# Feed-forward operations placed one by one between attention steps, and a last batch in row tiles

**Profiler page.** How to read it: one execution, slowest core, us unless ns; L and a number is a source line. 1 busy time by engine, 2 the same in 40 slices (tenths; PEclk the granted TensorE clock), 3 DMA queues, 4 the chain that set the end, 5 groups by cost and what they waited for, 6 DMA issues and landing times.

```text
span 664.1 us, 10040 instructions
## 1 busy us (share of the span) xinstructions
PE 504.9 (76%) x3018; PEld 372.1 (56%) x3018; DVE 460.8 (69%) x1264; ACT 351.3 (53%) x778; POOL 278.0 (42%) x261
## 2 busy tenths in 40 slices
PE   5934877767697488779789999979799798986312
PEld 3311222222277356557579999868688687975202
DVE  3267999999869468668446756946688396736635
ACT  2474555546168222122456666588546875697142
POOL 3106777878110455330148368425763132322000
PEclk9975999989989699999989999999899899998856
DMA  6906400000003499992322013100320000000000
GB/s 172 219 13 250 139 0 0 0 0 33 8 32 136 125 283 301 286 240 75 129 71 74 9 34 68 30 0 15 65 56 12 1 1 16 3 1 0 17 0 16
DMA packets 43800, 48.60 MB, mean 73 GB/s; under 512 B 5628, under 2 KB 40038, under 8 KB 43494
## 3 DMA queue, kind: packets, MB, share of 16 engines
q1 hardware_dynamic: 39910, 36.46, 19.4%
q0 software_dynamic: 3840, 11.54, 7.5%
HBM read 41.43 MB, written 6.56 MB: 72 GB/s over the span
## 4 chain that ended last, share of the span: by engine, by line
PE 31%; DVE 24%; issue 20%; ACT 11%; DMA 7%; POOL 6%; DVEq 1%; SPq 1%; another core or an unknown queue 0%; POOLq 0%; ACTq 0%
DVE hst L1418 7%; DMA wdn<-in_L_ffn_wd 5%; PE ps L1259 5%; PE ps L1202 4%; PE ps L1204 4%; PE ps L1203 4%; PE ps L905 3%; PE ps L1248 2%; ACT pr L790 2%; DVE hc L1427 2%; PE ps L1292 1%; PE ps L1311 1%; DVE ebuf L1554 1%; POOL G L555 1%; ACT L790 1%
## 5 line engine op out<-in xcount | busy, mean ns | idle before, releaser
L571 POOL TENSOR_TENSOR pn<-pr,pinv 128x512 f32<-128x512 f32 x64 | 66.6, 1041 | 116.4 <-DVE pinv L1776 106.8
L956 PE MATMUL ps<-hc,ident 128*128 128x512 f32 x128 | 74.4, 669 | 30.2 <-DVE hc L1427 28.7
L474 POOL TENSOR_TENSOR dbu<-du,brow 128x512 f32<-128x512 f32 x64 | 80.5, 1268 | 24.9 <-DVE hst L1418 18.5
L1418 DVE TENSOR_TENSOR_SCAN hst<-ps,dbu 128x512 f32<-128x512 f32 x64 | 77.8, 1217 | 4.3 <-ACT ps L652 4.3
L1259 PE MATMUL ps<-pT,cS 128*128 128x256 f32 x256 | 67.3, 385 | 14.7 <-DVE oT L1743 10.0
L790 ACT ACTIVATE pr<-ebuf,smin 128x256 f32<-128x256 f32 x128 | 63.8, 501 | 17.5 <-DVE smin L1767 15.7
L652 ACT ACTIVATE ps<-dtv,amat 128x510 f32<-128x510 f32 x64 | 44.1, 690 | 51.7 <-DVE hst L1418 51.5
L533 POOL DMA_INDIRECT G<-token_rows,idx_x x32 | 39.9, 1246 | 65.9 <-DVE ebuf L1634 31.5
L956 PEld LDWEIGHTS ps<-hc,ident 128*128 128x128 f32 x128 | 20.6, 199 | 70.6 <-DVE hc L1427 67.7
L555 POOL DMA_INDIRECT G<-expert_out,idx_g x48 | 51.7, 1076 | 11.3 <-issue 11.2
L1259 PEld LDWEIGHTS ps<-pT,cS 128*128 128x128 f32 x256 | 44.3, 191 | 20.1 <-ACT pT L798 10.3
(11 more groups left out here) (285 smaller groups left out, 1349.4 us busy)
## 6 DMA issues: line engine op xcount, KB each, us to landing
wgu<-in_L_ffn_wg SPq DMA_DIRECT2D x15, 384.0 KB
wgu<-in_L_ffn_wu SPq DMA_DIRECT2D x15, 384.0 KB
wdn<-in_L_ffn_wd SPq DMA_DIRECT2D x15, 384.0 KB
expert_out<-xn SPq DMA_DIRECT2D x16, 256.0 KB
wq<-in_L_xattn_Wq SPq DMA_DIRECT2D x1, 2048.0 KB, 9.8
wo<-in_L_xattn_Wo SPq DMA_DIRECT2D x1, 2048.0 KB, 15.4
wo<-in_L_ffn_w SPq DMA_DIRECT2D x2, 1024.0 KB, 7.2
x<-in_x SPq DMA_DIRECT2D x1, 1024.0 KB, 6.6
```

The costliest lines, as they stand in the source:

```text
L474: nc.gpsimd.tensor_tensor(dbu[:, j, :], du[:, j % 2, 512 * hb:512 * hb + 512], brow[:, j // 2, :], ALU.mult).then_inc(pool_dbu, 1)
L571: nc.gpsimd.tensor_tensor(pn[:, h % 2], pr[:, h % 2], pinv[:, h % 2, :].unsqueeze(2).to_broadcast([P, 2, L]), ALU.mult)\
L956: pe.matmul(bank(2 + j % 2), ident[:], hc[:, j % 2, :], start=(isinstance(m, int) and m + k == 0), stop=(isinstance(m, int) and m + k == N ...
L1418: V.tensor_tensor_scan(hst[:, j, :], bank(j % 2), dbu[:, j, :], 0.0, ALU.mult, ALU.add)\
```

**Old kernel.**

- median of 3 runs: 664.36 us (663.21 to 667.98)
- profiled execution, its own time: 666.0 us
- its span: 664.1 us
- mean granted TensorE clock: 0.919 of full
- TensorE matmul busy: 504.9 us (76%)
- VectorE busy: 460.8 us (69%)
- ScalarE busy: 351.3 us (53%)
- GpSimd busy: 278.0 us (42%)

**Task.**

```python
x = x + tanh(g_xattn[1]) * xattn(layernorm(x), ctx, mask)   # 16 heads of 128, 8 key/value heads
x = x + tanh(g_ffn[1])   * ffn(layernorm(x))

def ffn(x):                                   # per batch 256 rows, inner = 1024
    h = silu(bitlinear158(x, w1, b1))         # rms_norm, 8-bit rounding of rows, ternary weights
    h = gelu(h, approximate=False)
    h = layer_norm(h, ln_g, ln_b)             # over the 1024
    return bitlinear158(h, w2, b2)
```

**Patch.** The values of the heads alternate between banks 3 and 5 (before: bank 5); turned probabilities are all in bank 4 (before: banks 3 and 4). The next batch's turned normalised rows go to bank 2 instead of bank 0, and `xnT3`, `cT` and `cS` get two buffers. Gathers, sums of experts and feed-forward pieces are called one by one at new slots, on either side of `o_low` and `q_low` on VectorE and of `o_high`, `q_high` and `exps` on ScalarE, with a schedule of its own for batch `B - 2`. The last batch's feed-forward is written as `tail_*` functions by 128-row tile `k` and half `n` of the inner width, ahead of the finish of batch `B - 2`.

```diff
-                A(pT[:, h % 2]..., bank(3 + h % 2), ACT.Copy).then_inc(pT_ready, 1)
+                A(pT[:, h % 2]..., bank(4), ACT.Copy).then_inc(pT_ready, 1)
...
-                A(oT[0][:, h % 2], bank(5)[:, 0:L], ACT.Copy).then_inc(o_hi, 1)
+                A(oT[0][:, h % 2], bank(3 + 2 * (h % 2))[:, 0:L], ACT.Copy).then_inc(o_hi, 1)
...
             def turn_p(b, h):
-                wait_count(pe, pT_ready, i - 1)
+                wait_count(pe, pT_ready, i)
...
             def values(b, h):
-                wait_count(pe, o_ready, i)
+                wait_count(pe, o_ready, i - 1)
...
# turn_xn3: bank 0 -> bank 2; waits for q_ready(16 b) -> for f_h(2 (b - 1)) if b > 1
# GpSimd, gathers of batch b + 1: h < 8, two each -> 3, 2, 1, 2, 2, 0, 3, 3 at h = 0..7
# ScalarE, slot loop
+                for f, at in feeds(slot):          # between turned_p and o_high
+                    if at == (12 if f < B - 2 else 10):
+                        silu(f, 1)
+                    if at == 12 and f == B - 2:
+                        gelu(f, 0)
+                        gelu(f, 1)
+                    if at == 18 and f < B - 2:
+                        squares(f, 1)
+                    if at == (22 if f < B - 2 else 20):
+                        turned_hidden(f, 1)
...
+                for f, at in feeds(slot):          # behind exps
+                    if at == (11 if f < B - 2 else 9):
+                        silu(f, 0)
+                    if at == 13 and f < B - 2:
+                        gelu(f, 0)
+                        gelu(f, 1)
+                    if at == 15 and f < B - 2:
+                        deviations(f, 0)
...
-                    if at == 11:
-                        for k in range(2):
-                            silu(f, k)
-                    if at == 13:
-                        for k in range(2):
-                            gelu(f, k)
-                    if at == 14:
-                        deviations(f)
-                    if at in (16, 17):
-                        squares(f, at - 16)
-                    if at == 19:
-                        for k in range(2):
-                            turned_hidden(f, k)
# VectorE, slot loop: add_choices, add_experts, centred, normal_hidden, largest
# and scale_round called singly, ahead of o_low or behind q_low
+                    if at == (16 if f < B - 2 else 14):
+                        centred(f, 0)
+                    if at == (17 if f < B - 2 else 15):
+                        normal_hidden(f, 0)
+                    if at == (18 if f < B - 2 else 16):
+                        largest(f, 0)
+                    if at == (19 if f < B - 2 else 17):
+                        scaled(f)
...
+                    if at == (22 if f < B - 2 else 27):
                         finish(f)
+                if slot == NH * B + 7:
+                    tail_stats(0)
+                    tail_stats(1)
+                if slot == NH * B + 8:
+                    tail_norm(0)
+                if slot == NH * B + 10:
+                    tail_norm(1)
+                if slot == NH * B + 11:
+                    tail_round(0)
+            tail_round(1)
+            for k, n: tail_hidden(k, n)
+            tail_parts(0); tail_parts(1); tail_variance(0); tail_middle()
+            tail_centred(0); tail_normal(0); tail_variance(1); tail_centred(1); tail_normal(1)
+            tail_largest(0); tail_mean_square(0); tail_largest(1); tail_mean_square(1)
+            tail_scaled(0); tail_rounded(0, 0); tail_rounded(0, 1)
+            tail_scaled(1); tail_rounded(1, 0); tail_rounded(1, 1)
+            tail_finish(0); tail_finish(1)
# TensorE, behind its slot loop
+            tail_turn_in(0); tail_into(0); tail_turn_in(1); tail_into(1)
+            tail_turn_hidden(0, 0); tail_turn_hidden(0, 1); tail_out(0)
+            tail_turn_hidden(1, 0); tail_turn_hidden(1, 1); tail_out(1)
...
+            def tail_into(k):
+                for n in range(2):
+                    for j in range(2):
+                        last = pe.matmul(bank((7 - 5 * n, 3 + n)[k]), xqT[:, H * k + P * j:H * k + P * j + P],
+                                         w1T[:, j, 512 * n:512 * n + 512], start=(j == 0), stop=(j == 1))
+                    last.then_inc(f_h_done, 1)
...
+            def tail_parts(n):                     # VectorE: mean and variance of tile 0
+                step(V.bn_stats(stats[:, 4 + n, :], hbuf[:, 0, 512 * n:512 * n + 512]))
...
+            def tail_rounded(k, n):                # ScalarE: second half of the rounding
+                A(hq[:, FI * k + 512 * n:FI * k + 512 * n + 512], hbuf[:, k, 512 * n:512 * n + 512], ACT.Copy,
+                  bias=-MAGIC).then_inc(f_hq, 1)
```

More of the change, by code:

```diff
@@ L244, in build_program @@
         yb = flat_b[:, 11 * H:13 * H].rearrange("p (a n) -> p a n", a=2)
+        xnT3 = [sb(f"xnT3_{k}", [P, 2, 2, L], F32R) for k in range(2)]
+        cT = [sb(f"cT{k}", [P, 2, L], F32R) for k in range(2)]
+        cS = sb("cS", [P, 2, 2, DM])
         squared = flat_a[:, 5 * FI:6 * FI]
@@ L319, in build_program @@
         comb_steps, ln_steps = sem("comb_steps"), sem("ln_steps")
[L321 to L322 removed]
         def feeds(slot):
[L326 removed]
+            return [(f, slot - NH * (f + 1)) for f in range(B - 1) if 0 <= slot - NH * (f + 1) <= 27]
         block = ctx.enter_context(nc.Block())
@@ L431, in _ @@
             for b in range(B):
-                sp_.wait_ge(f_out, b + 1)
-                dma(out_rows[b], yb).then_inc(d_out, 16)
-            sp_.wait_ge(d_out, 16 * B)
+                if b + 1 < B:
+                    sp_.wait_ge(f_out, b + 1)
+                    dma(out_rows[b], yb).then_inc(d_out, 16)
+            for k in range(2):
+                sp_.wait_ge(f_out, B + k)
+                dma(out_rows[B - 1][:, k], yb[:, k]).then_inc(d_out, 16)
+            sp_.wait_ge(d_out, 16 * B + 16)
             for k in range(2):
@@ L580, in root_of, with tail_root @@
                     .then_inc(f_root[which], 1)
+            def tail_root(which, i, k):
+                src, dst = ((fve, frt), (fms, frm))[i]
+                pool.wait_ge(f_var[which], 2 * B - 2 + 2 * i + k + 1)
+                nc.gpsimd.tensor_tensor(dst[:, which, k:k + 1], src[:, which, k:k + 1], mhalf[:, 0:1], ALU.pow)\
+                    .then_inc(f_root[which], 1)
             root3(0)
@@ L584, in _ @@
                 pool.wait_ge(d_eo[k], 16 * (NG // 2))
-            for slot in range(SLOTS_ALL):
+            for slot in range(NH * B + 5):
                 b, h = divmod(slot, NH)
@@ L863, in _ @@
                     q_high((slot + 2) // NH, (slot + 2) % NH)
+                for f, at in feeds(slot):
+                    if at == 8 and f == B - 2:
+                        turned(f)
+                    if at == 13 and f == B - 2:
+                        deviations(f, 0)
+                    if at == 16 and f < B - 2:
+                        deviations(f, 1)
+                    if at == 16 and f == B - 2:
+                        squares(f, 1)
+                    if at == 19 and f == B - 2:
+                        turned_hidden(f, 0)
                 if slot < NH * B:
@@ L867, in _ @@
                     preload(1, ACT.Silu)
-                for f, at in feeds(slot):
-                    if at == IN:
-                        turned(f)
-                    if at == 11:
-                        for k in range(2):
-                            silu(f, k)
-                    if at == 13:
-                        for k in range(2):
-                            gelu(f, k)
-                    if at == 14:
-                        deviations(f)
-                    if at in (16, 17):
-                        squares(f, at - 16)
-                    if at == 19:
-                        for k in range(2):
-                            turned_hidden(f, k)
+                if b + 1 < B:
+                    if h == 13:
+                        norm_high(b + 1)
+                    if h == 14:
+                        context_rows(b + 1)
+                for f, at in feeds(slot):
+                    if at == (11 if f < B - 2 else 9):
[4 more added lines that the diff above has]
+                    if at == 15 and f < B - 2:
+                        deviations(f, 0)
+                    if at == 14 and f == B - 2:
+                        deviations(f, 1)
+                    if at == (17 if f < B - 2 else 15):
+                        squares(f, 0)
+            tail_turned(0)
+            tail_turned(1)
+            tail_silu(0, 0)
+            tail_silu(0, 1)
+            tail_silu(1, 0)
+            tail_silu(1, 1)
+            tail_gelu(0, 0)
+            tail_gelu(0, 1)
+            tail_gelu_whole()
+            tail_deviation()
+            tail_squares(0)
+            tail_squares(1)
+            tail_rounded(0, 0)
+            tail_rounded(0, 1)
+            tail_turned_hidden(0, 0)
+            tail_turned_hidden(0, 1)
+            tail_rounded(1, 0)
+            tail_rounded(1, 1)
```

(161 more changed lines are left out.)

308 lines of the change are left out of this document (241 added, 67 removed).

**Estimate beforehand.** TensorE was taken to pace plain attention steps, with late ScalarE and VectorE copies stalling loaded ones and a one-chain tail behind. From 664.4 us, 12 us in attention and 7 us in the tail came off: 645 us, range 633 to 657.

**Outcome.** The kernel now needs 4.4% less time.

The changed kernel takes 635.58 us (median of 4 runs, 634.99 to 636.35) against 664.89 us for the kernel before in the same series: ratio 0.9555, 95% interval 0.9517 to 0.9593, that is 29.3 us less.

What follows compares the result with a forecast made beforehand.

Steps and rivals of the forecast that it cites:

- TensorE sets the pace in plain steps, 3.43 us each, and stalls in the others: Batch 0 attention steps without feed-forward work: TensorE paces, 3.43 us per head, sixteen 54.9 us; a fully loaded batch takes 78.2 us.
- ScalarE and VectorE, late with copies behind bunched pieces, make the stalls: Around Silu and Gelu: bunched ScalarE and VectorE work delays copies that transposes and value products await; ScalarE busy 18.09 of 20 us.
- A third of the stalls is won, 5 us in each of two batches and 2 us at the end: Attention steps: spreading pieces wins a third of the stalls, about 5 us in each fully loaded batch, 2 us last, 12 together.
- The stalls as a difference of 78.2 and 54.9 us, less 6 us of matmuls: One batch's attention steps: 78.2 us pass against 54.9 us plain; 6 us are TensorE's feed-forward matmuls and transposes, some 17 us stalls.
- Two banks let the values run ahead: Attention steps: two banks let values run ahead of the last copy's remainder; no separate size, within the 12 us.
- One bank for turned probabilities as the way to slower: Attention transposes wait for ScalarE's previous-head copy; 0.3 us over 64 steps loses 19 us, giving 676 us; slower had chance 0.05.
- The tail, 7 us: Last batch's feed-forward behind attention, a 39.2 us chain: row tiles, overlapping halves and moving the former batch's finish win 7 us.
- 1.90 us for the second hidden product: Last batch's feed-forward: with row tiles the second hidden product no longer waits for the first's banks, worth 1.90 us.
- The other two terms: Last batch: halves overlapping in rounding, turning and output, about 3.5 us; former batch's finish leaving the statistics' way, 1.6 us.
- The table loads stay: ScalarE in the attention steps: the change keeps the table loads, Silu, Exp, Gelu, Exp per batch; no gain counted.

**Why the prediction was near, and which step was mis-sized.**

The forecast was 645 us (633 to 657), from 12 us won in the attention steps and 7 us in the last batch's feed-forward; measured were 635.6 us, by the traces 22.0 and 7.4 us. The main cause of the outcome is the new placement of the feed-forward pieces between the attention steps. With all of them put back at their former slots, and everything else of the change kept, the kernel took 653.4 us instead of 635.6 us, so that 17.8 of the 29.3 us stand on it. The tiled last batch alone, put on the kernel before, gave 6.0 us. The former places of the expert gathers and sums cost 6.1 us, the former batch boundary (bank 0, single buffers, later copies) 5.1 us, the former banks of values and probabilities nothing (635.65 us). One by one these four parts cost 29 us, 5 us more than the 24.0 us that lie between the tiled last batch alone and the whole change, so they lean on each other.

- **TensorE sets the pace in plain steps, 3.43 us each, and stalls in the others: right.** Steps 16 to 19, counted from 0, take 3.3 to 3.5 us in both kernels. The first batch takes 51.7 and 50.7 us, less than 16 such steps (54.9 us), as its first steps only fill the pipeline. In the third batch the kernel before had TensorE busy 66.0 of 78.0 us.
- **ScalarE and VectorE, late with copies behind bunched pieces, make the stalls: right.** (The Silu and Gelu between 510 and 530 us, on which this was read, belong to the second batch's feed-forward, beside the third batch's attention.) With the feed-forward slots put back TensorE waits 18.2 us in ten waits for ScalarE's copy of the turned probabilities; the changed kernel has 5.0 us. The kernel before has two banks for them and no such wait in its list; there the same lateness shows at other products. Two adjacent squares of 1.15 us on ScalarE made one of these waits 2.70 us long, and moving two such pieces into one step, with the mean they need, lengthened batches 1 and 2 by 3.0 and 2.5 us.
- **A third of the stalls is won, 5 us in each of two batches and 2 us at the end: this is the term that was mis-sized.** The traces have 8.3, 7.2 and 5.5 us, and 1.0 us in the first batch, 22.0 us where 12 us were forecast. The stalls of 17 us were taken from one batch (78.2 us, less 54.9 us of plain steps and 6 us of feed-forward products) and the third was a guess. The batch before it took 69.3 us, only 8.4 us above 54.9 and 6, and the changed kernel won 8.3 of them; of the 17 us it won 7.2. The last batch was priced as an end of 2 us and gave 5.5 us. The boundary between batches was not in the forecast either: ScalarE copied the next batch's rows only behind both Gelu pieces, which held VectorE for 4.47 us and TensorE for 2.43 us. But with the former boundary put back the four steps around it are only 1.0 us longer, as the step behind it becomes shorter.
- **The stalls as a difference of 78.2 and 54.9 us, less 6 us of matmuls: near, with a part that is not waiting.** The feed-forward products of that batch are busy for 6.3 us, as estimated. TensorE is idle 12.0 us there, not 17. A part of the rest is time at half clock: behind 2.43 us of idleness at the boundary, TensorE ran 3.4 us at a granted 0.51 (the 1.2 GHz level), and three such stretches stand in the former kernel's trace (at 447, 477 and 525 us) where the new one has none; near the end each has one (604 and 586 us). The code alone does not settle it: with the tiled last batch alone put on the kernel before, the same waits at 476 and 524 us were followed by full clock, and the third batch took 76.2 instead of 78.0 us. So I estimate the clock at about 1.8 of the 7.2 us there, and how much of it is in the medians stays open.
- **Two banks let the values run ahead: wrong.** They are worth nothing here. With one bank TensorE waits 7.9 us in six waits for VectorE's remainder before the values, and the time is the same (635.65 us). By the code TensorE's output product of the same step needs the same remainder a moment later.
- **One bank for turned probabilities as the way to slower: it did not come.** The wait for ScalarE's copy is there, 5.0 us in all, but the former banks do not make the kernel faster.
- **The tail, 7 us: right in sum, by terms that cancel.** From the last attention sum to the end 44.5 us became 37.1 us, and the tail alone gave 6.0 us on the chip. Of the 1.90 us for the second hidden product 0.8 us came: its wait of 1.51 us for the banks of the first is gone, but both products still run one after the other, 603.76 to 605.65 and 606.33 to 608.23 us, with the second tile's turning and copy between them, 4.5 us in all where the former kernel had 5.3 us (629.69 to 634.99). The other two terms were larger than forecast: from the last attention sum to the first hidden product 10.1 us became 7.6 us (1.6 us forecast, for the former batch's finish behind the statistics), from the end of the second to the end of the program 29.1 us became 25.1 us (3.5 us forecast). That the sum met the forecast is luck.
- **The table loads stay: right.** Each kernel has 14 loads of 1.28 us from 330 us on. At one of them of the changed kernel a copy ends at 438.10 us, the load starts at 438.12 and Gelu at 439.41. The Trainium skill, "ScalarE: Activation LUTs", section "What ACT_TABLE_LOAD costs", gives 1283 ns for the load and a drain of 1380 ns more for every switch. This case's trace agrees with the load (1.28 us) and not with the drain.

How the rest of the 17.8 us is divided among the single pieces was not tried. Where the parts lean on each other is seen at one place: with the gathers at their former slots GpSimd keeps the inverse root of a variance back, and VectorE waits 3.05 us for it, while in the kernel before the variance itself came later and GpSimd waited 2.29 us for it. The gathers' 6.1 us are thus at least in part a loss that the new feed-forward slots would bring with the former gathers, and need not be a gain over the kernel before.

**What to carry to other kernels.**

In a software pipeline over several engines, look for the step in which an in-order queue holds a copy that TensorE needs behind a long piece of other work, and move one piece by one step; the steps' lengths, from one event of a kind to the next, show it better than busy shares. Ask of every wait which event made it late, not which ended it: here the bank that the waits before the values named was worth nothing, and the placement of the side work 17.8 us. Look at the clock column behind a stall, and look in more than one execution: the same stall had half clock behind it in one and full clock in another.

**What the runs showed of the hardware.**

- Two VectorE operations on two values per partition, which take 0.15 to 0.19 us in nine of their twelve calls, took 1.00, 0.52 and 1.79 us in the other three, and each time came to their end with GpSimd's multiplication.

```profile
463.85 1.03 POOL L573 TENSOR_TENSOR pn<-pr,pinv 128x512 f32<-128x512 f32 x1
463.91 1.00 DVE L1994 TENSOR_TENSOR famax<-famax,frm 128x2 f32<-128x2 f32 x1 [1.05 <-POOL frm L581]
...
465.05 1.10 POOL L557 DMA_INDIRECT G<-expert_out,idx_g  x1 [0.17 <-issue]
...
465.47 1.79 DVE L2001 SCALAR_TENSOR_TENSOR fqs<-fqs,frm 128x2 f32<-128x2 f32 x1
...
466.18 1.05 POOL L573 TENSOR_TENSOR pn<-pr,pinv 128x512 f32<-128x512 f32 x1
```

  The first ends at 464.91 us and GpSimd's at 464.88, the second at 467.26 and GpSimd's at 467.23. The Trainium skill, "SBUF — State Buffer", section "SBUF: two separate sides", calls the port pair of the two engines "an **exclusive lock**, not a bandwidth split", for VectorE operations with two inputs in SBUF too. The trace agrees for the first, which began behind GpSimd's. The second began 0.71 us ahead of the multiplication, while a gather was under way; beside another gather, at 484.40 us, the first operation took 0.19 us, so what held the second until the multiplication began stays open.
- One wait of TensorE, 2.43 us for the next batch's rows, was followed by 3.4 us at a granted 0.51 in the kernel before and by 3.4 us at 1.00 with the former boundary put back into the changed kernel. With the tiled last batch alone the same wait was followed by 0.60 once and by 1.00 once. In the changed kernel a wait of 1.68 us was followed by full clock and one of 2.46 us, at 585.6 us, by half clock.
